# First edge stage of a graph network: attributes turned 16 tiles at a time, layers one and two per 8 tiles

## What was changed

- Attributes are copied and turned once for 16 tiles (128 columns) in place of once for 4 (32 columns).
- Layers one and two run for 8 tiles at a time, over two banks (4 and 5). Layer one takes its 32 rows of the turned attributes from their own row group, alternating between two row groups and the two banks; its weights are laid out four times over the partitions.
- The sums go between two banks (0 and 1); the third now serves the layers.
- The loops of TensorE and ScalarE hold two rounds in their body.
- The records of the first 32 tiles come by a transfer of their own, as does their list of rows.
- The weights of the three layers are loaded and scaled, and x + z is added, in the sort stage.

```diff
+def two_rounds(engine, body):
+
+    even, odd = body(0), body(1)
+    for u in range(UN):
+        even(0, u, False)
+    with engine.Fori(0, (ROUNDS - 3) // 2) as i:
+        for u in range(UN):
+            odd(i * 2 + 1, u, False)
+        for u in range(UN):
+            even(i * 2 + 2, u, False)
+    for u in range(UN):
+        odd(ROUNDS - 2, u, False)
+    for u in range(UN):
+        even(ROUNDS - 1, u, True)
...
+            for h in range(2):
+                for to, of in enumerate((0, 2, 3, 1)):
+                    sp.dma_start(c.ew3[h * MUL:h * MUL + MUL, to * MUL:(to + 1) * MUL],
+                                 a["L1_gnn_fc_w3"][:, of * MUL:(of + 1) * MUL]).then_inc(s_ew, 16)
...
+            dve.wait_ge(s_ew, (8 + 2 + UN) * 16)
+            for b0, b1, by in ((0, 2, 1.0), (2, 3, 0.5773502691896258), (3, 4, 1.0)):
+                v.tensor_scalar(c.ew3[:, b0 * MUL:b1 * MUL], c.ew3[:, b0 * MUL:b1 * MUL], MUL ** -0.5 * by, None, ALU.mult)
+            dve.wait_ge(s_zd, 16)
+            v.tensor_tensor(c.x[:, :, :], c.x[:, :, :], c.z[:, :, :], ALU.add)
...
     for j in range(ST):
+        if s_list is not None and j in (0, soon):
+            pool.wait_ge(s_list, 1 if j == 0 else 2)
...
-        sum_bank = [(0, 1, 5)[u % 3] for u in range(UN - 1)] + [1]
-        back = [next(k for k in range(1, UN) if sum_bank[u - k] == sum_bank[u]) for u in range(UN)]
...
-            sp.dma_start(rec[:, :, :], c.rec_dram.rearrange("(p j) f -> p j f", p=P)).then_inc(s_rec, 16)
...
+            given = c.rec_dram.rearrange("(p j) f -> p j f", p=P)
+            sp.dma_start(rec[:, 0:SOON, :], given[:, 0:SOON, :]).then_inc(s_rec, 16)
+            sp.dma_start(rec[:, SOON:, :], given[:, SOON:, :]).then_inc(s_rest, 16)
...
+            def attributes(r, k):
+                wait(act, s_tp, r - 1)
+                nc.scalar.copy(attr[:, k % 2, :].rearrange("p (j b) -> p j b", j=UN),
+                               rec[:, bass.ds(r * UN, UN), R_ATTR:R_ATTR + NB]).then_inc(s_at, 1)
...
+            def layer1(o, k):
+                act.wait_ge(s_l1, o + 1)
+                wait(act, s_l2, o - 1)
+                for e in range(2):
+                    r = nc.scalar.activation(h1[:, k % 2, e * 2 * P:(e + 1) * 2 * P], bank[4 + e][:, 0:2 * P], ACT.Silu,
+                                             scale=float(NB) ** -0.5)
+                r.then_inc(s_h1, 1)
+
+            def layer2(o, k):
+                act.wait_ge(s_l2, o + 1)
+                wait(act, s_wt, o * 2 - 2)
+                for e in range(2):
+                    r = nc.scalar.activation(h2[:, k % 2, e * 2 * P:(e + 1) * 2 * P], bank[4 + e][:, 2 * P:], ACT.Silu,
+                                             scale=float(MUL) ** -0.5)
+                r.then_inc(s_h2, 1)
...
+            def body(parity):
+                def tile(i, u, last):
+                    half, at = u // OCT, u % OCT
+                    o = i * 2 + half
+                    left = 1 - half if last else 2
+                    if not (last and u == UN - 1):
+                        weigh(i + (u + 1) // UN, i * UN + u + 1, (u + 1) % UN)
+                    if at == 0 and left >= 1:
+                        layer2(o + 1, half + 1)
+                    if u == 1 and not last:
+                        attributes(i + 1, parity + 1)
+                    if u == 4 and not last:
+                        turned(i + 1, parity + 1)
+                    if at == 6 and left >= 2:
+                        layer1(o + 2, half)
+                return tile
...
-            each_round(act, tile)
+            act.wait_ge(s_rest, 16)
+            two_rounds(act, body)
...
-            v.tensor_tensor(c.x[:, :, :], c.x[:, :, :], c.z[:, :, :], ALU.add)
             v.memset(acc[:, :, :], 0.0).then_inc(s_acc, 1)
...
             dve.wait_ge(s_rec, 16)
-            v.tensor_copy(c.dst_all[:, :], rec[:, :, R_DST]).then_inc(s_ring, 1)
+            v.tensor_copy(c.dst_all[:, 0:SOON], rec[:, 0:SOON, R_DST]).then_inc(s_list, 1)
...
-                v.tensor_tensor(flat(acc, b), flat(acc, b), bank[sum_bank[u]][:, 0:P + 1], ALU.add).then_inc(s_acc, 1)
+                v.tensor_tensor(flat(acc, b), flat(acc, b), bank[u % 2][:, 0:P + 1], ALU.add).then_inc(s_acc, 1)
...
+            dve.wait_ge(s_rest, 16)
+            v.tensor_copy(c.dst_all[:, SOON:], rec[:, SOON:, R_DST]).then_inc(s_list, 1)
...
-            def turn(g_, k):
-                pe.wait_ge(s_at, g_ + 1)
-                wait(pe, s_h1, g_)
-                wait(pe, s_h2, g_)
-                nc.tensor.transpose(bank[4][0:GM * NB, 0:P], attr[:, k % GR, :], c.ident[:, :]).then_inc(s_tp, 1)
...
+            def turn(r, k):
+                pe.wait_ge(s_at, r + 1)
+                wait(pe, s_h2, r * 2)
+                nc.tensor.transpose(bank[5][:, 0:P], attr[:, k % 2, :], c.ident[:, :]).then_inc(s_tp, 1)
+
+            def layer1(o, half, k):
+                if half == 0:
+                    pe.wait_ge(s_att, o // 2 + 1 if isinstance(o, int) else k[1] + 1)
+                wait(pe, s_h1, o)
+                wait(pe, s_h2, o)
                 for q in range(2):
-                    r = mm(bank[4][:, (1 + q) * P:(2 + q) * P], w1[:, q, :], attr_t[:, k % GR, :],
-                           start=True, stop=True)
+                    for e in range(2):
+                        at = (half * 2 + e) * GM * NB
+                        r = mm(bank[4 + e][:, q * P:(q + 1) * P], w1[at:at + GM * NB, q, :],
+                               attr_t[at:at + GM * NB, k[0] % 2, :], start=True, stop=True)
                 r.then_inc(s_l1, 1)
 
-            def layer2(g_, k):
-                pe.wait_ge(s_h1, g_ + 1)
-                wait(pe, s_h2, g_)
-                mm(bank[4][:, P:3 * P], w2[:, :], h1[:, k % GR, :], start=True, stop=True).then_inc(s_l2, 1)
+            def layer2(o, k):
+                pe.wait_ge(s_h1, o + 1)
+                wait(pe, s_h2, o)
+                for e in range(2):
+                    r = mm(bank[4 + e][:, 2 * P:], w2[:, :], h1[:, k % 2, e * 2 * P:(e + 1) * 2 * P], start=True, stop=True)
+                r.then_inc(s_l2, 1)
...
-                wait(pe, s_acc, j + 2 - back[u])
+                wait(pe, s_acc, j)
...
-            def tile(i, u, last):
-                j, g_, k, at = i * UN + u, i * GR + u // GM, u // GM, u % GM
-                left = NG - 1 - g_ if last else GR
-                if at == 0 and left >= 1:
-                    layer2(g_ + 1, k + 1)
-                if at == 2 and left >= 2:
-                    turn(g_ + 2, k + 2)
-                if at == 3 and left >= 2:
-                    layer1(g_ + 2, k + 2)
-                if at >= 2 and left >= 1:
-                    weights(g_ + 1, k + 1, at - 2)
-                sums(i, j, u)
-
-            pe.wait_ge(s_w3, 3)
+            def body(parity):
+                def tile(i, u, last):
+                    half, at, j = u // OCT, u % OCT, i * UN + u
+                    o, g_ = i * 2 + half, i * GR + half * 2
+                    left = 1 - half if last else 2
+                    if at == 0 and left >= 1:
+                        layer2(o + 1, half + 1)
+                    if at in (2, 3):
+                        weights(g_ + 1, half * 2 + 1, at - 2)
+                    if u == 3 and not last:
+                        turn(i + 1, parity + 1)
+                    if at == 5 and left >= 2:
+                        layer1(o + 2, half, (parity + 1, i + 1))
+                    if at >= 6 and left >= 1:
+                        if at == 6:
+                            pe.wait_ge(s_h2, o + 2)
+                        weights(g_ + 2, half * 2 + 2, at - 6)
+                    sums(i, j, u)
+                return tile
```

More of the change, by code:

```diff
@@ L45 @@
 GR = UN // GM
+OCT = 8
+NO = ST // OCT
+SOON = 2 * UN
 NB = 8
@@ L239, in sort_and_first_norm @@
         s_pick = c.sem("s_pick")
+        s_ewz = c.sem("s_ewz")
+        s_ew = c.sem("s_ew")
         s_row = c.sem("s_row")
@@ L273, in _ @@
                 sp.dma_start(zr[:, s, :], zeros[:, :]).then_inc(s_zero, 16)
+            for h in range(2):
+                for to, of in enumerate((0, 2, 3, 1)):
+                    sp.dma_start(c.ew3[h * MUL:h * MUL + MUL, to * MUL:(to + 1) * MUL],
+                                 a["L1_gnn_fc_w3"][:, of * MUL:(of + 1) * MUL]).then_inc(s_ew, 16)
+            sp.wait_ge(s_ewz, 2)
+            for q in range(2):
+                sp.dma_start(c.ew2[q * MUL:q * MUL + MUL, q * MUL:q * MUL + MUL], a["L1_gnn_fc_w2"]).then_inc(s_ew, 16)
+            for j in range(UN):
+                lo = j % 2 * MUL
+                sp.dma_start(c.ew1[j * NB:j * NB + NB, j % GM // 2, lo:lo + MUL], a["L1_gnn_fc_w1"]).then_inc(s_ew, 16)
             sp.wait_ge(s_z, 1)
@@ L300, in _ @@
                            allow_small_or_imprecise_dtypes=True).then_inc(s_const, 1)
+            nc.gpsimd.memset(c.ew1[:, :, :], 0.0).then_inc(s_ewz, 1)
+            nc.gpsimd.memset(c.ew2[:, :], 0.0).then_inc(s_ewz, 1)
```

(91 more changed lines are left out.)

## What the kernel has to compute

```python
# first layer: weighted sum over the edges
xn = _layernorm(x, axis=-1)
XF = jnp.matmul(xn, filters)
out = jax.ops.segment_sum(edge_weight[:, None] * XF[dst], src, num_segments=3125)
x = x + out + mix(xn)
...
# second layer: weights of each edge from its 8 attributes (independent of x)
h = silu(edge_attr_8 @ fc_w1 * (1.0 / sqrt(8.0)))
h = silu(h @ fc_w2 * (1.0 / sqrt(64.0)))
w = h @ fc_w3 * (1.0 / sqrt(64.0))
wA, wB, wC, wD = jnp.split(w, 4, axis=1)
m0a = wA * es * sh0
...
```

## Baseline

| | before |
|---|---|
| median of three runs | 3159.12 us |
| profiled execution, its own time | 3168.11 us |
| span of that execution in the profile | 3166.3 us |
| TensorE busy, share of the span | 65% |
| VectorE busy | 57% |
| ScalarE busy | 33% |
| GpSimd busy | 47% |
| granted TensorE clock, mean of the execution | 0.822 |

### Its profile

One profiled execution on the slowest core, in us unless ns is written; L12 is line 12 of the kernel. 1 busy time (PEld: TensorE's weight loads), 2 busy tenths in 40 slices (PEclk: granted clock), 3 DMA queues, 4 the chain that ended last, 5 costly groups with the idle time before them and its releaser, 6 DMA issues. The chain is left out here.

```text
span 3166.3 us, 56740 instructions
## 1 busy us (share of the span) xinstructions
PE 2048.2 (65%) x15503; PEld 1458.1 (46%) x15503; DVE 1797.2 (57%) x3851; ACT 1035.1 (33%) x3259; POOL 1488.5 (47%) x1511
## 2 busy tenths in 40 slices
PE   5440000079888898787688779966665565647997
PEld 1330000044444444665544368855555555635665
DVE  7610000055555555576489968878888887575332
ACT  1000000045554554232244310036555555411333
POOL 0877777666776667000000000047777777002554
PEclk8555555578898888888899889989999999858999
DMA  3100000055666556200001155456666666242333
GB/s 141 46 6 6 6 7 6 17 191 190 195 200 195 193 192 172 53 8 18 22 27 34 35 112 112 103 191 205 199 198 199 195 197 183 30 149 81 56 57 47
DMA packets 168660, 338.47 MB, mean 107 GB/s; under 512 B 40824, under 2 KB 103531, under 8 KB 168040
## 3 DMA queue, kind: packets, MB, share of 16 engines
q1 hardware_dynamic: 99944, 197.35, 19.6%
q0 software_dynamic: 68608, 139.81, 18.1%
HBM read 244.06 MB, written 92.96 MB: 106 GB/s over the span
## 5 line engine op out<-in xcount | busy, mean ns | idle before, releaser
L543 POOL DMA_INDIRECT e_g<-y_rows,dst_all x464 | 472.3, 1018 | 653.8 <-POOLq L1359 510.2
L543 POOL DMA_INDIRECT g<-z_rows,dst_all x464 | 441.0, 950 | 196.3 <-issue 131.0
L306 POOL DMA_INDIRECT rec_sorted<-rec_in,row x416 | 418.1, 1005 | 200.3 <-issue 130.7
L1963 ACT ACTIVATE e_ohs<-e_oh,rec 128x64 f32<-128x64 f32 x1392 | 359.3, 335 | 272.4 <-PE bank L2038 158.0
L2032 PE MATMUL bank<-e_prod,e_oh 128*64 128x128 f32 x928 | 197.4, 296 | 255.4 <-DVE e_prod L1994 248.6
L737 PE MATMUL bank<-ident,e_attr 128*32 128x128 f32 x116 | 36.0, 310 | 468.6 <-DVE e_w L686 450.3
L714 DVE TENSOR_TENSOR acc<-acc,bank 128x129 f32 x464 | 134.5, 290 | 303.4 <-PE bank L769 169.1
L682 DVE TENSOR_TENSOR x<-x,z 125x6400 f32<-125x6400 f32 x1 | 6.8, 6826 | 429.3 <-PEq L171 429.3
L769 PE MATMUL bank<-g,oh 128*64 128x129 f32 x1856 | 218.3, 326 | 48.3 <-DVE acc L714 37.5
L651 ACT ACTIVATE g<-g,rec 128x256 f32<-128x256 f32 x464 | 233.6, 504 | 26.1 <-DMA g<-z_rows,dst_all 22.9
L737 PEld LDWEIGHTS bank<-ident,e_attr 128*32 128x32 f32 x116 | 11.2, 96 | 498.2 <-DVE e_w L686 451.0
(11 more groups left out here) (428 smaller groups left out, 5171.7 us busy)
## 6 DMA issues: line engine op xcount, KB each, us to landing
w_rows<-e_wout SPq DMA_DIRECT2D x116, 512.0 KB
e_w<-w_rows SPq DMA_DIRECT2D x116, 512.0 KB
mx_shf<-q_rows SPq DMA_DIRECT2D x192, 125.0 KB, 3.2
ex_w<-in_L_ffn_W SPq DMA_DIRECT2D x16, 512.0 KB, 10.2
rec<-rec_sorted SPq DMA_DIRECT2D x2, 3712.0 KB, 12.1
g<-z_rows,dst_all POOLq DMA_INDIRECT x464
e_g<-y_rows,dst_all POOLq DMA_INDIRECT x464
rec_sorted<-rec_in,row POOLq DMA_INDIRECT x416, 2.1
```

What stands on the lines that cost most here:

```text
L306: nc.gpsimd.indirect_dma_start(out=c.rec_dram, out_offset=bass.IndirectOffsetOnAxis(ap=row[0:n, t:t + 1], axis=0), in_=rec_in[0:n, t, :], ...
L543: nc.gpsimd.indirect_dma_start(out=slots[j % UN], out_offset=None, in_=table, in_offset=bass.IndirectOffsetOnAxis(ap=c.dst_all[:, j:j + 1] ...
L1963: r = nc.scalar.activation(ohs[:, u % 4, d, :], oh[:, u % (2 * OG), :], ACT.Copy, scale=flat(rec, j)[:, R_SH + 1 + d:R_SH + 2 + d])
```

## Timing with the edit

The edit hardly moved the run time (-0.48%).

| | before | after |
|---|---|---|
| median | 3165.61 us (20 runs, 3149.3 to 3183.39) | 3151.83 us (20 runs, 3137.08 to 3163.36) |
| ratio | 1 | 0.9952, 95% interval 0.9934 to 0.9970 |
| span of the profiled execution | 3166.3 us | 3158.1 us |

The kernel is 13.8 us faster where 35 us were forecast, from a base that is itself 6.5 us above the three runs that the forecast started from. In the two profiled executions the difference is complete at the last add of the edge stage: it starts at 1278.71 us after and at 1286.87 us before, 8.2 us earlier, and the spans differ by 8.2 us. Of these, 5.0 us stand already at the stage's first add (649.97 us after, 654.97 before), so the loop itself, from first to last add of a tile's sums, took 628.7 us where it had taken 631.9. The profiled execution of the changed kernel is one of its longer ones (3159.8 us).

A forecast was written before the change was run, and what follows sets the result against it. The prediction took GpSimd's gathers, 1.255 us a tile, to bound the edge stage once TensorE was relieved. From 3159 us it took 31 us for the stage and 4 us for entry and sort: 3124 us, range 3106 to 3148.

The forecast's parts named there:

- the pace that the forecast started from: First edge stage, kernel before: a tile takes 1.344 us, from 372 tiles in 500 us.
- That TensorE stands close to the pace of the gathers, and that the gathers come next at 1.255 us a tile: First edge stage: TensorE has little idle time; GpSimd's gathers, 0.950 us plus 0.305 us to the next, allow 1.255 us.
- That about 57 us of TensorE's work in 500 us would go: First edge stage: three quarters of 28.4 us of attribute turns, and up to half of layer one's 72.7 us, go.
- That TensorE would then drop behind the gathers for good and the stage gain 31 us: Edge stage: gain capped by the gather pace at 464 tiles x 0.089 us = 41 us; three quarters taken, 31 us.
- That losing the third bank of the sums is the way to a slower kernel: Edge stage: TensorE's 33.1 us waits for adds double, stage grows about 31 us, 3186 us; slower by over 1%: chance 0.06.
- That entry and sort together give 4 us: Before the edge loop: first gather 9.8 us earlier, 6 us counted back for x + z under the scatters; net 4 us.
- The base: Whole kernel before the change: the 3159 us from which the forecast subtracted its gains.

## Review

### Why the prediction was right about the work and wrong about the time

The main cause: the pace that the forecast started from, 1.344 us a tile, was an average over two levels of TensorE's clock. At the whole clock the gathers came every 1.287 us already and came every 1.257 us after the change; at half clock a tile took 1.5 to 1.6 us in both kernels; and after the change the clock was half more often, 201 of 612 us where it had been 149 in the profiled executions (the mean clock of a whole execution had a median of 0.8215 over twenty runs, and of 0.827 over 45 runs of the kernel before). So from VectorE's first add of a tile's sums to its last the loop took 628.7 us where it had taken 631.9, although turns and layer-one products had shrunk by 51 us in 500.

That the clock sets the pace was shown by adding products whose results nobody reads. With four of 128x256 per 8 tiles the changed kernel kept a clock of 1.00 in place of 0.82, 389 gathers fell in 500 us in place of 373, and it took 3137.1 us instead of 3151.8. With one per four tiles the kernel before gained as much, 3148.8 us where the runs of the kernel before beside it had 3166.0.

| kernel, 656 to 1268 us | whole clock, stretches of 26 us or more: gathers, us a tile | TensorE busy there | wholly at half clock |
|---|---|---|---|
| before | 345 in 444 us, 1.287 | 87% | 149 us |
| before, entry of the change alone | 350 in 450 us, 1.286 | 87% | 112 us |
| before, sums on two banks | 362 in 465 us, 1.285 | 85% | 74 us |
| after | 101 in 127 us, 1.257 | 78% | 201 us |
| after, two unread products per 8 tiles | 332 in 417 us, 1.256 | 87% | 90 us |

*That TensorE stands close to the pace of the gathers, and that the gathers come next at 1.255 us a tile.* Right at the whole clock: there the changed loop gathers every 1.256 to 1.257 us. At half clock it is TensorE that is busy without a gap, before and after.

*That about 57 us of TensorE's work in 500 us would go.* Right in size: turns 28.4 to 8.7 us, layer one 72.7 to 41.5 us, together 51 us.

*That TensorE would then drop behind the gathers for good and the stage gain 31 us.* This step failed. It took the whole distance from 1.344 to 1.255 us as TensorE's work at one clock. Of these 0.089 us only 0.030 could be had at the whole clock (1.287 to 1.257), an estimated 14 us over 464 tiles; the rest was the share of the half clock, at which TensorE stayed the slower side. And that share was taken as given, but it grew: the clock fell about every 20 us in most of the loop. The 52 us more at half clock cost an estimated 10 us (52 x (1 - 1.257/1.558), with 129 gathers in 201 us at half clock), most of what the whole clock had given.

Nor does the 0.030 us seem to come from the lighter load of TensorE: with two unread products per 8 tiles it was as busy at the whole clock as before the change (87%), and the pace stayed at 1.256. What in the new loop gave it is not shown. It is not settled either why the clock fell more often. Products added to TensorE raised it in both kernels; but with the sums on two banks, where TensorE waited more, it stood higher too.

The Trainium skill describes such a thing in "TensorE: Matmul & The Clock Gate", section "A second HAM failure mode: psum-queue depth-cycling": a bf16 kernel whose TensorE pauses shortly and often between groups of products sees its clock oscillate between the two levels. The trace of the changed kernel agrees: its clock goes between 0.50 and 1.00, and TensorE's longest wait from 700 to 1200 us is 1.1 us.

*That losing the third bank of the sums is the way to a slower kernel.* The wait that it named did nearly double, from 33.1 to 63.7 us, but the lost bank is not what held the loop: with two banks alone in the kernel before, that wait grew to 49.8 us and the kernel took 3157.5 us against 3166.0, no slower, and gathered at the whole clock every 1.285 us, as with three.

*That entry and sort together give 4 us.* Right in kind, and smaller at the first gather: x + z under the scatters held one of them for 6.77 us, the sort's last scatter started 5.5 us later, and the first gather stood 2.7 us earlier. In the profiles of four more kernels with this entry the last scatter started 7.0 to 8.7 us later than in the kernel before, and the first gather stood between 1.3 us earlier and 0.5 us later. The stage's first add came 5.0 us earlier in the changed kernel and 2.3 to 4.9 in those four. The Trainium skill, page "SBUF — State Buffer", section "SBUF: two separate sides", says that a VectorE operation with two inputs in SBUF, if it starts first, holds the port pair that it shares with GpSimd for its whole length against a GpSimd operation that reads SBUF. The 6.77 us scatter, which takes its row numbers from SBUF, beside the 6.81 us addition that started 0.9 us ahead of it agrees.

*The base.* The three runs that the forecast started from had a median of 3159.1 us, twenty have 3165.6; so 6.5 of the 27.8 us between the forecast 3124 and the measured 3151.8 us are the base's, and about 21 us are the sum's.

What stays open: how the 13.8 us divide. In the two profiled executions 5.0 of the 8.2 us stand at the stage's first add; in time, the entry alone measured 0.9969 (0.9944 to 0.9995) and the whole change 0.9952 (0.9934 to 0.9970), too close to tell apart.

### What to carry to other kernels

Before counting a cut in TensorE's work as time, split the stage by the granted clock, read the pace at each level, and ask what the engine will do with the time it gains: here it waited at the whole clock, and the clock was half more often. A cheap test is to add products that nobody reads; here they made the kernel before 17 us faster and the changed one 15 us faster by the medians. And the VectorE addition over a large buffer was not hidden under GpSimd's indirect DMAs: it held one for 6.77 us where its neighbours took 0.95.

### What was not expected of the hardware

After the change the clock kept falling although no wait of TensorE from 700 to 1200 us was longer than 1.1 us and the engine was busy 78% in a stretch at the whole clock; two unread products per 8 tiles went with a mean clock of 0.92 in place of 0.82, four with 1.00. Yet more waiting doesn't always go with a lower clock: with the sums of the kernel before on two banks, TensorE waited 49.8 us for the adds in place of 33.1 and the clock was 0.95 in place of 0.87. And busy rows alone don't bring the whole clock back at once: in one execution of the kernel with the entry and the unread products the clock stayed at half from 646 to 700 us and beyond (0.61 from 700 to 720 us), with TensorE busy in 53.66 of those 54 us. That kernel's nine runs spread from 3139 to 3197 us, so such a start may be what makes some of them long; one was seen in a trace, and it is not shown for the others.
